# Three-image pipelining of the tail of a four-layer image kernel, with one elementwise sum on GpSimd

**Trace summary.** The page is one execution under the profiler, slowest core; times in us unless marked ns, Lnnn a source line. Parts: engine busy times, 40 slices in busy tenths (PEclk is TensorE's granted clock), DMA queues, the critical chain, the costliest instruction groups (busy, mean ns, idle before and its releaser), DMA issues.

```text
span 4094.7 us, 90050 instructions
## 1 busy us (share of the span) xinstructions
PE 3356.9 (82%) x32900; PEld 1228.3 (30%) x32900; DVE 2880.7 (70%) x3545; ACT 1850.5 (45%) x2702; POOL 2218.6 (54%) x1099
## 2 busy tenths in 40 slices
PE   5669999389999999999999999999996467667444
PEld 2334444112122222222222222222221446555433
DVE  3643455389989899899899999899997464642034
ACT  0125655345555455555455555455552445553010
POOL 0000000079999999999999999999996000000000
PEclk9889999689999999999999999999998677778555
DMA  6574887566666656666566666566665234435487
GB/s 161 130 166 92 183 174 165 143 146 145 154 147 150 144 138 150 149 151 150 136 147 150 151 150 148 137 146 151 153 153 124 68 112 121 121 83 126 97 212 207
DMA packets 495588, 586.47 MB, mean 143 GB/s; under 512 B 72354, under 2 KB 335138, under 8 KB 489819
## 3 DMA queue, kind: packets, MB, share of 16 engines
q1 hardware_dynamic: 484596, 563.66, 59.6%
q10 hardware_dynamic: 10560, 16.93, 1.7%
HBM read 409.91 MB, written 184.54 MB: 145 GB/s over the span
## 4 chain that ended last, share of the span: by engine, by line
PE 30%; issue 28%; POOL 28%; DVE 5%; DMA 4%; ACT 4%; SPq 1%; ACTq 0%; POOLq 0%; DVEq 0%
POOL arena L1128 26%; PE ps L597 7%; PE ps L556 6%; PE ps L604 4%; PE ps L668 3%; ACT arena L887 2%; DMA arena<-l_dram 2%; PE ps L754 2%; POOL arena L1116 2%; PE ps L776 2%; DVE arena L1468 1%; PE ps L849 1%; PE ps L650 1%; DVE arena L1497 1%; PE ps L825 1%
## 5 line engine op out<-in xcount | busy, mean ns | idle before, releaser
L1422 DVE TENSOR_TENSOR arena<-ps,arena 128x1024 f32<-128x1024 f32 x1792 | 2107.4, 1220 | 204.0 <-PE ps L650 172.5
L1128 POOL TENSOR_TENSOR arena<-arena 128x1024 f32<-128x1024 f32 x896 | 1931.9, 2195 | 556.0 <-ACT arena L990 556.0
L668 PE MATMUL ps<-arena,w_mix 128*32 128x512 f32 x10752 | 1438.1, 607 | 79.4 <-POOL arena L1128 79.4
L990 ACT ACTIVATE arena<-ps 128x1024 f32<-128x1024 f32 x896 | 918.9, 1026 | 1025.4 <-PE ps L660 1014.6
L650 PE MATMUL ps<-arena,sel 48*128 48x512 bf16 x3584 | 702.0, 385 | 24.5 <-issue 15.2
L650 PEld LDWEIGHTS ps<-arena,sel 48*128 48x128 bf16 x3584 | 190.1, 93 | 944.9 <-issue 936.5
L660 PE MATMUL ps<-norms,opw 57*128 57x512 bf16 x1792 | 348.2, 384 | 49.1 <-ACT arena L922 17.5
L556 PE MATMUL ps<-arena,w_conv 32*32 32x512 f32 x9216 | 349.7, 657 | 43.4 <-issue 32.9
L668 PEld LDWEIGHTS ps<-arena,w_mix 128*32 128x32 f32 x10752 | 214.2, 108 | 467.5 <-issue 467.5
L1143 POOL COPY arena<-arena 32x130 f32<-32x130 f32 x32 | 9.3, 291 | 585.1 <-DVE arena L1470 584.1
L887 ACT ACTIVATE arena<-arena,nmr,rstd 128x128 f32<-128x128 f32 x768 | 301.1, 482 | 12.0 <-DVE nmr L1181 12.0
(11 more groups left out here) (151 smaller groups left out, 2168.1 us busy)
## 6 DMA issues: line engine op xcount, KB each, us to landing
arena<-pad SPq DMA_DIRECT2D x768, 260.0 KB, 7.7
split_dram<-arena SPq DMA_DIRECT2D x64, 768.0 KB, 3.6
arena<-split_dram SPq DMA_DIRECT2D x1536, 32.0 KB, 3.0
x_dram<-arena SPq DMA_DIRECT2D x16, 2048.0 KB, 7.0
l_dram<-arena SPq DMA_DIRECT2D x128, 256.0 KB, 4.6
arena<-x_dram SPq DMA_DIRECT2D x16, 2048.0 KB, 13.0
arena<-l_dram SPq DMA_DIRECT2D x32, 1024.0 KB, 17.1
pad<-arena SPq DMA_DIRECT2D x8, 2080.0 KB, 16.4
```

Source lines behind the costliest of these rows:

```text
L668: m = pe.matmul(ps[C * g:C * g + C, SUM + chunk % 2, :], w_mix[:, s, :], ring[:, (first + g // 2) % size, NPX * (g % 2):NPX * (g % 2) + NP ...
L990: nc.scalar.activation(ring_p[:, slot, :], ps[:, POOL_BANK:POOL_BANK + 2, :].rearrange("p a n -> p (a n)"), ACT.Tanh).then_inc(tanh_p, 1)
L1128: nc.gpsimd.tensor_tensor(slot, slot, pixels(chunk % 2, SPREAD[n // 2], n % 2), ALU.mult).then_inc(prod_p, 1)
L1422: nc.vector.tensor_tensor(slot, weights, pixels(par, ONCE[n // 2], n % 2), ALU.mult).then_inc(prod_d, 1)
```

**Starting point.**

| | before |
|---|---|
| time, median of 3 runs | 4096.14 us (4093.57 to 4103.01) |
| profiled execution: its time, its span | 4096.5 us, 4094.7 us |
| TensorE clock granted, mean | 0.901 |
| TensorE busy | 3356.9 us (82%) |
| VectorE busy | 2880.7 us (70%) |
| ScalarE busy | 1850.5 us (45%) |
| GpSimd busy | 2218.6 us (54%) |

**Computes.**

```python
x = x + _L0_conv_ref(_gn(x), ...)   # 3x3 convolution, batch norm, relu, circular filters
x = x + _L1_conv_ref(_gn(x), ...)   # tanh operator from channel norms, applied to 3x3 patches
x = x + _L2_conv_ref(_gn(x), ...)   # attention
x = x + _L3_conv_ref(_gn(x), ...)   # spectral product times a wrapped 3x3 convolution
...
def _L2_conv_ref(x, gate_w, gate_b):
    x_gray = jnp.mean(x, axis=1, keepdims=True)
    dog = _conv(x_gray, gk1, pad) - _conv(x_gray, gk2, pad)
    gx, gy = _conv(dog, sobel_x, 1), _conv(dog, sobel_y, 1)
    mag = jnp.sqrt(gx * gx + gy * gy + 1e-06)
    att = jax.nn.sigmoid(mag * gate_w[0] + gate_b[0])
    return x * (1.0 + ALPHA * att)
...
def _L3_conv_ref(c, w1r, w1i, w2r, w2i, conv_w, conv_b):
    g = _global_transform(c, w1, w2)          # rfft2, 16 modes of each axis mixed over channels, irfft2
    l = _local_transform(c, conv_w, conv_b)   # 3x3, wrapped
    return g * l
```

**Modification.** The tail loops are reordered. An iteration t now works on three images: t (gating, gn3, row and column transforms, bands), t+1 (gn2's normalisation and the attention map) and t+2 (statistics of gn2). x of an image has three tiles instead of two; the gated values are written over the normalised ones in `xn3`, which loses its two padding columns; gn2 and gn3 have separate slots for scale and shift. The sum of x and layer 1's result moves from VectorE to GpSimd. The convolution of image t-1 is cut into four pieces of taps for each half and set between the gray sums and between the row transforms. The loads of image 0 are issued in the last chunk of layer 1. The weights of the spectral product are loaded once image 6's bands and row transforms are done. Small scratch tiles of the batch norm share memory with others. The diff, cut to its core:

```diff
-        rstd = sb("rstd", [P, 2, C])
-        nmr = sb("nmr", [P, 2, C])
+        rstd = sb("rstd", [P, 4, C])
+        nmr = sb("nmr", [P, 4, C])
...
-        xd = [planes(8192), planes(0)]
-        ld = [planes(12288), planes(4096)]
-        xn3 = [planes(16384, PW), planes(20544, PW)]
-        cpad = [part(24704 + XSPAN * n, XSPAN).rearrange("p (r w) -> p r w", w=PW) for n in range(2)]
-        lo3 = part(33544, 2 * G * NPX).rearrange("p (a g n) -> p a g n", a=2, g=G)
-        z = part(37640, C * 2 * KX).rearrange("p (c r x) -> p c r x", c=C, r=2)
+        xd = [planes(8192), planes(0), planes(4096)]
+        ld = [planes(16384), planes(28996)]
+        xn3 = [planes(12288), planes(20480)]
+        cpad = [part(24576 + XSPAN * n, XSPAN).rearrange("p (r w) -> p r w", w=PW) for n in range(2)]
+        lo3 = part(33416, 2 * G * NPX).rearrange("p (a g n) -> p a g n", a=2, g=G)
+        z = part(37512, C * 2 * KX).rearrange("p (c r x) -> p c r x", c=C, r=2)
...
-            def tail_in(t):
-                sp.dma_start(xd[t % 2], x1_dram[t]).then_inc(xd_loaded[t % 2], 16)
-                rows_in(ld[t % 2], image(l1_dram, t), ld_loaded[t % 2])
+            def x1_in(t):
+                sp.dma_start(xd[t % 3], x1_dram[t]).then_inc(xd_loaded[t % 3], 16)
+
+            def l1_in(t):
+                rows_in(ld[t == 1], image(l1_dram, t), ld_loaded[t % 2])
...
+                if n + 1 == B * CHUNKS:
+                    l1_in(0)
+                    x1_in(0)
...
-            tail_in(0)
-            tail_in(1)
+            l1_in(1)
+            x1_in(1)
+            x1_in(2)
...
+            sp.wait_ge(x2_done, 4)
+            l1_in(2)
             for t in range(B):
-                par = t % 2
-                if t >= 2:
-                    bands_out(t - 2, 0)
                 sp.wait_ge(x3_done, 4 * (t + 1))
-                sp.dma_start(x3_dram[t], xd[par]).then_inc(x3_stored[par], 16)
-                if t >= 2:
-                    bands_out(t - 2, 1)
-                if t + 2 < B:
+                sp.dma_start(x3_dram[t], xd[t % 3]).then_inc(x3_stored[t % 3], 16)
+                if t >= 1:
+                    bands_out(t - 1, 0)
+                if t + 3 < B:
+                    sp.wait_ge(x2_done, 4 * (t + 3))
+                    l1_in(t + 3)
+                if t >= 1:
+                    bands_out(t - 1, 1)
+                if t + 3 < B:
                     sp.wait_ge(gn3.out, 4 * (t + 1))
-                    sp.wait_ge(x3_stored[par], 16 * (t // 2 + 1))
-                    tail_in(t + 2)
-
-            sp.wait_ge(x3_stored[0], 16 * (B // 2))
-            sp.wait_ge(gn3.out, 4 * (B - 1))
+                    sp.wait_ge(x3_stored[t % 3], 16 * (t // 3 + 1))
+                    x1_in(t + 3)
+
+            sp.wait_ge(x3_stored[(B - 2) % 3], 16 * ((B - 2) // 3 + 1))
+            sp.wait_ge(bands_ready, B - 1)
+            sp.wait_ge(dfth_mm, 4 * (B - 1))
...
-                    after(pe, att_tanh, t)
+                    after(pe, sob_sq, t)
...
-            def conv3(t, half):
-
-                if half == 0:
-                    pe.wait_ge(halo_ready, t + 1)
-                after(pe, conv3_evac, 2 * t + half)
-                conv(w_conv3, cpad[t % 2], half, 0).then_inc(conv3_mm, 1)
+            def conv3(t, half, taps):
+
+                if taps[0] == 0:
+                    if half == 0:
+                        pe.wait_ge(halo_ready, t + 1)
+                    after(pe, conv3_evac, 2 * t + half)
+                m = conv(w_conv3, cpad[t % 2], half, 0, taps)
+                if taps[-1] == TAPS - 1:
+                    m.then_inc(conv3_mm, 1)
 
             pe.wait_ge(w3_loaded, 16 * 3 * G)
             pe.wait_ge(shift_loaded, 32)
             pe.wait_ge(sum_evac, START + EVAC_CREDIT + B * CHUNKS)
-            for t in range(B + 2):
-                if t >= 2:
-                    conv3(t - 2, 0)
-                if t < B:
-                    group_means(gn2, t)
-                    group_vars(gn2, t)
+            TAP_PARTS = ((0, 1), (2, 3), (4, 5), (6, 7, 8))
+            for t in range(-2, B + 1):
                 for n in range(4):
-                    if 1 <= t <= B:
-                        dft_rows(t - 1, n)
-                    if t < B and n:
-                        gray_sum(t, n - 1)
-                if t < B:
-                    gray_sum(t, 3)
-                if 1 <= t <= B:
-                    dft_columns(t - 1)
-                if t < B:
-                    blur(t)
-                    sobel(t)
-                if t >= 2:
-                    conv3(t - 2, 1)
-                if t < B:
+                    if 0 <= t + 1 < B:
+                        gray_sum(t + 1, n)
+                    if t >= 1:
+                        conv3(t - 1, 0, TAP_PARTS[n])
+                if 0 <= t + 1 < B:
+                    blur(t + 1)
+                if 0 <= t < B:
                     after(pe, dftw_copy, 3 * t)
                     group_means(gn3, t)
+                if 0 <= t + 1 < B:
+                    sobel(t + 1)
+                if 0 <= t < B:
                     group_vars(gn3, t)
+                for n in range(4):
+                    if t >= 1:
+                        conv3(t - 1, 1, TAP_PARTS[n])
+                    if 0 <= t < B:
+                        dft_rows(t, n)
+                    if t + 2 < B:
+                        if n == 2:
+                            group_means(gn2, t + 2)
+                        if n == 3:
+                            group_vars(gn2, t + 2)
+                if 0 <= t < B:
+                    if t + 2 < B:
+                        pe.wait_ge(gn2.shifted, t + 3)
+                    dft_columns(t)
...
-            for t in range(B + 2):
-                if t < B:
-                    group_root(gn2, t)
-                    after(act, bands_ready, t - 1)
-                    after(act, dfth_mm, 4 * (t - 1))
-                for q in range(4):
-                    if t < B:
-                        normalise(gn2, t, q, xn3[t % 2], xd[t % 2])
-                    if 1 <= t <= B:
-                        dft_out(t - 1, q)
-                if t < B:
-                    act.wait_ge(gray_mm, t + 1)
+            for t in range(-2, B + 1):
+                if 0 <= t + 1 < B:
+                    after(act, bands_ready, t)
+                    after(act, dfth_mm, 4 * t)
+                    for q in range(4):
+                        normalise(gn2, t + 1, q, xn3[(t + 1) % 2], xd[(t + 1) % 3])
+                    act.wait_ge(gray_mm, t + 2)
                     nc.scalar.copy(gray[:, 2:W + 2], ps[:, 5, 0:W]).then_inc(gray_done, 1)
-                if t >= 2:
-                    conv3_out(t - 2, 0)
-                if t < B:
-                    act.wait_ge(dog_mm, t + 1)
+                if t >= 1:
+                    conv3_out(t - 1, 0)
+                if 0 <= t + 1 < B:
+                    act.wait_ge(dog_mm, t + 2)
                     nc.scalar.copy(dog[:, 1:W + 1], ps[:, 5, W:2 * W]).then_inc(dog_copy, 1)
-                    act.wait_ge(sob_mm, t + 1)
+                    act.wait_ge(sob_mm, t + 2)
+                    after(act, gain_done, t + 1)
                     nc.scalar.activation(r2[:, :], ps[:, 5, 2 * W:3 * W], ACT.Square)
                     nc.scalar.activation(rn[:, :], ps[:, 5, 3 * W:4 * W], ACT.Square).then_inc(sob_sq, 1)
-                    act.wait_ge(mag_sum, t + 1)
+                if 0 <= t < B:
+                    group_root(gn3, t)
+                if 0 <= t + 1 < B:
+                    act.wait_ge(mag_sum, t + 2)
                     nc.scalar.activation(rn[:, :], ra[:, :], ACT.Sqrt).then_inc(mag_root, 1)
-                    act.wait_ge(mag_root, t + 1)
+                for q in range(4):
+                    if 0 <= t < B:
+                        normalise(gn3, t, q, xn3[t % 2], xd[t % 3])
+                        if q:
+                            dft_out(t, q - 1)
+                if 0 <= t + 1 < B:
+                    act.wait_ge(mag_root, t + 2)
                     nc.scalar.activation(r2[:, :], rn[:, :], ACT.Tanh, scale=gate_h[:, 0:1], bias=gate_h[:, 1:2]).then_inc(att_tanh, 1)
-                if 1 <= t <= B:
-                    spectrum(t - 1)
-                if t >= 2:
-                    conv3_out(t - 2, 1)
-                if t < B:
-                    group_root(gn3, t)
-                    act.wait_ge(att_mul, 4 * (t + 1))
-                    for q in range(4):
-                        normalise(gn3, t, q, xn3[t % 2], xd[t % 2])
+                if t + 2 < B:
+                    group_root(gn2, t + 2)
+                if 0 <= t < B:
+                    dft_out(t, 3)
+                if t >= 1:
+                    conv3_out(t - 1, 1)
+                if 0 <= t < B:
+                    spectrum(t)
...
+            def quarter(tile, q):
+                return tile[:, QC * q:QC * q + QC, :]
+
+            def tail_sum(i):
+
+                tile, l1 = xd[i % 3], ld[i == 1]
```

(139 more changed lines are left out.)

**Outcome.** Faster: a run takes 1.7% less time than it did.

| | before | changed |
|---|---|---|
| time, median | 4099.58 us (4 runs) | 4028.97 us (4 runs, 4021.63 to 4031.34) |
| ratio to before | 1 | 0.9825 (95%: 0.9804 to 0.9846) |
| profiled execution: time, span | 4096.5, 4094.7 us | 4031.34, 4029.5 us |
| TensorE clock granted, mean | 0.901 | 0.909 |
| GpSimd busy | 2218.6 us | 2344.2 us |

The account below looks back on a forecast made before the run. The tail was taken as bound by an engine-to-engine chain within one image; savings of 90 us in seven steps, 8 in the last, 11 at the first load and 10 at the end, together 119 us, gave 3978 us (3938 to 4025).

Parts of the forecast that it names:

- The cause of the gain: Tail: the next image's gn2 normalisation and attention map run beside this image's gating; seven steps save 90 us.
- the rival for the gain: Tail, from a follow-up: convolution one image behind, in pieces, fills TensorE's gaps; step near 65 us; no chance given.
- The forecast chain: Tail, per image in series: gray sums and half a convolution, gn3 statistics, normalisation, gn2's variance, transposes; 58 us.
- The cost of a step: Tail, from one image to the next: 58 us instead of 70.9, over seven steps; the last 8 us shorter.
- The first term: TensorE after the transposes: gray sums 9.5 us and half a convolution 11 us, together 20.5 us.
- The third term: gn3 normalisation with three copies of row transforms, 14.3 us, then about 7 us until gn2's variance is through.
- The second term: gn3 statistics round up to the normalisation: 8 us, 4.6 before, since blur, Sobel and an eviction stand between.
- The lead-in: Before the first transposes: early first load saves, second image's load and sum now precede the first gating; 11 us credited.
- The sum on GpSimd: Tail: the change takes the sum of x and layer 1's result from VectorE; no separate size given.
- The end of the tail: From the last transpose to the spectral product, 41.2 us before: one half convolution less saves 10 us.
- The strongest way to the other side: Tail: x's load waits behind the second convolution half's store; load, sum, statistics chain, 72 us an image, 4105 us; slower 0.03.

**Why the prediction was right in direction and too large.**

**The cause of the gain: right.** The kernel got faster (ratio 0.9825, 0.9804 to 0.9846) because one image's gating and statistics on VectorE now run beside the next image's gn2 normalisation on ScalarE and its gray sums on TensorE. Before, VectorE waited in every image for the gradient squares at the end of that chain. The idle time of VectorE in front of the magnitude, which those squares release, all eight images, in groups by line: first the kernel before, then the changed one.

```profile
L1447 DVE SCALAR_TENSOR_TENSOR ra<-r,rn 128x128 f32<-128x128 f32 x8 | 2.3, 293 | 186.9 <-ACT rn L1056 186.9
```

```profile
L1499 DVE SCALAR_TENSOR_TENSOR ra<-r,rn 128x128 f32<-128x128 f32 x8 | 2.7, 335 | 18.6 <-ACT rn L1073 18.6
```

With a wait added that makes ScalarE start that normalisation only after gating and statistics, and nothing else undone, the kernel took 4104.9 us (ratio to before 1.0006, 0.9997 to 1.0016): the whole gain is gone. VectorE's waits did not vanish, they moved: a step of the new order has one of 13.1 us before gn3's means and two, of 11.2 and 4.5 us, before gn2's.

The convolution's new place is the rival for the gain. In the trace before, both halves already ran beside the chain, one next to the gating and one next to gn3's normalisation, and the transposes waited for ScalarE:

```profile
3432.31 12.30 PE L556 MATMUL ps<-arena,w_conv 32*32 32x512 f32 x288
...
3446.11 7.86 DVE L1468 STREAM_TRANSPOSE arena<-arena 128x4096 f32<-128x4096 f32 x1 [1.89 <-ACT arena L887]
...
3480.11 9.75 PE L556 MATMUL ps<-arena,w_conv 32*32 32x512 f32 x288
...
3483.44 4.63 DVE L1453 TENSOR_TENSOR arena<-arena,ra 128x1024 f32<-128x1024 f32 x4
```

In the new order the first half stands inside the chain, between the gray sums. Moving it therefore took nothing off the chain. No run has the overlap with the convolution in its old place.

The forecast chain (gray sums and half a convolution, gn3's statistics round, normalisation, gn2's variance, transposes) is the one that the trace shows.

**The cost of a step: the step that failed.** The forecast added up one image's chain to 58 us in place of 70.9; the full steps took 65.0 us. Seven steps were to save 98 us and saved 58.6, which is most of what the forecast had too much; the largest single part of it is the place of the halo copies, some 23 us. Term by term, for one image of the trace after:

| us | forecast | measured |
|---|---|---|
| transposes' end to last piece of the first convolution half | 20.5 | 27.2 |
| from there to the gn3 normalisation | 8 | 5.7 |
| normalisation to the next transposes | 21.3 | 23.8 |
| transposes | 8 | 8.2 |

The first term is 6.7 us too small. It had only TensorE's busy time in it. It left out the 3.3 us before the first quarter is normalised, and it took the halo copies as free; TensorE sat idle for them for 2.9 us. They are on the critical path now: they run while VectorE gates, took 1.1 to 1.2 us each instead of 0.29, and held back the first convolution piece and, behind it in TensorE's order, the gray sums. With VectorE made to wait for the copies, they took 0.29 us, the term fell to 24.0 us, the step to 61.6 us and the kernel to 4001.0 us. With the first half of the convolution put whole behind the gray sums and the copies left slow, the term was 24.3 us and the kernel took 3996.6 us. The seven steps together became 22.8 us shorter in the first case and 29.9 us in the second, so the halo's place cost about 23 us; the second also saves by not cutting the half (9.75 us in one piece, 11.6 in four).

The third term is 2.5 us too small. The forecast took 14.3 us for the normalisation with three copies of row transforms, as if these copies never had to wait. ScalarE waited 0.3 and 2.3 us for them, since the row transforms stand behind convolution pieces in TensorE's order. The second term was 2.3 us too large.

**TensorE's clock after a wait.** TensorE works at the lower of its two levels (1.2 of 2.4 GHz) after some of its waits for ScalarE. Stretches of one step in the trace after (columns: busy us of each engine, granted clock, DMA share, GB/s):

```profile
3404.70:3412.70 8.00, 5.50 (x82) 3.86 (x80) 7.13 (x36) 6.92 (x20) 0.00 (x0) 0.84 0.95 208
3412.70:3416.80 4.10, 4.10 (x66) 1.06 (x65) 0.00 (x0) 3.67 (x9) 0.00 (x0) 0.50 1.21 202
3416.80:3430.00 13.20, 12.35 (x219) 8.71 (x216) 1.74 (x9) 7.91 (x15) 0.00 (x0) 1.00 0.26 44
3430.00:3441.60 11.60, 2.12 (x128) 2.02 (x129) 11.56 (x8) 6.27 (x15) 3.06 (x3) 0.52 0.69 182
3441.60:3445.40 3.80, 3.78 (x16) 3.48 (x16) 3.80 (x4) 3.80 (x11) 3.67 (x4) 0.50 0.67 280
```

The first gray quarter after 9.3 us of idleness took 3.78 us at a clock of 0.50, the later ones 2.05 us at 1.00; a convolution piece 4.08 us against 2.35. In the first term this explains little of the miss: four gray sums took 9.9 us and four pieces 11.6, against 9.5 and 11 in the forecast, whose figures were means of a trace with both levels in it. In the third term it shows more. With the wait added that holds the normalisation behind the gating, the first row transform ran at a granted clock of 1.00 instead of 0.57, ScalarE waited 1.1 us for the copies instead of 2.6, and the term was 22.3 us instead of 23.8:

```profile
3536.85 2.00 PE L766 MATMUL ps<-k,arena 128*128 128x64 f32 x16 [2.51 <-ACT arena L908]
```

In the changed kernel's step the same transform took 3.27 us. No run took the lower clock away by itself, so its share of the whole chain is not shown.

**The lead-in: wrong.** For the time from layer 1's last product to the first large transpose I credited 11 us net, the early first load less the second image's load and sum, and got 1.3 us. The load itself was worth more than that: with it put back behind layer 1 the lead-in was 24.6 us longer and the kernel took 4049.1 us. But the new order wants the second image loaded, summed and measured before the first may be gated. Counted from that last product, the first image's gain map was ready 27.2 us earlier than before (40.8 instead of 68.0 us); then the gating waited 17.9 us for the second image, where it had not waited at all, and from the gating to the transposes it took 40.7 us instead of 32.5, because gn3's normalisation now has the row transforms' copies in it and the transposes wait behind gn2's variance for the third image. In the timeline after, GpSimd waits for the second image's x, and VectorE's small instructions run beside GpSimd's sum of the third image:

```profile
3167.10 9.30 POOL L1172 TENSOR_TENSOR arena<-arena 128x1024 f32<-128x1024 f32 x4 [19.80 <-DMA arena<-x_dram]
...
3182.93 9.23 POOL L1172 TENSOR_TENSOR arena<-arena 128x1024 f32<-128x1024 f32 x4 [6.53 <-DMA arena<-l_dram]
3183.96 0.19 DVE L1202 COPY mu<-ps 128x32 f32<-128x32 f32 x1 [1.15 <-PE ps L551]
3184.18 3.43 DVE L1205 TENSOR_TENSOR dev<-st,mu 128x32 f32<-128x32 f32 x2
3187.65 2.30 DVE L1207 TENSOR_TENSOR dev<-dev 128x64 f32<-128x64 f32 x1
3189.98 2.38 DVE L1210 SCALAR_TENSOR_TENSOR dev<-dev,st 128x32 f32<-128x32 f32 x2
```

The last three lines are five instructions. They took 8.1 us where the same five took 0.9 us for the image before, when GpSimd was idle. With the sum back on VectorE they were fast again and the lead-in was 3.2 us shorter.

**The sum on GpSimd: nothing gained.** The forecast counted it as work taken off VectorE; VectorE had idle time in the step anyway. Back on VectorE, with all else of the change kept, the kernel took 4019.9 us (ratio 0.9815, 0.9791 to 0.9839, against 0.9825), the steps stayed at 65 us.

**The end of the tail: right.** 10 us were forecast for the half convolution less between the last transposes and the spectral product; 9.6 us came. That the two are so close is partly luck: the half that went had taken 12.6 us there, but the two that stay start 1.5 us later, behind the halo copies, and take 1.5 us longer. The last step was 52.4 us where 50 were forecast, with one copy shut out for 9.05 us; it took 48.6 us in two of the other kernels, where all eight copies took 1.2 us there. The strongest way to the other side that was named, a chain through the load of x at 72 us an image, did not occur: in the full steps GpSimd's sum follows its halo copies at once, with no wait for a load.

**What to carry to other kernels.**

When an order of work is changed so that engines overlap, look at which pairs of instructions now run beside each other, above all VectorE instructions with two SBUF inputs and GpSimd, and at what small work on GpSimd stands in front of an in-order queue elsewhere. A piece of work that depends on a late input should stand behind the work that does not, even where cutting it into pieces seems to fill gaps; a wait that keeps two engines apart can make the kernel faster. A chain should be summed from the moment its first input exists, with the first quarter's time in it, and not from busy times.

**What the runs showed of the hardware.**

- VectorE and GpSimd shut each other out for whole instructions. Eight halo copies of 0.29 us took 1.1 to 1.2 us each beside eight gating instructions of 1.22 us, one copy for each; in three of the traces one copy took 9.04 to 9.05 us, through all eight (copies alone took 0.29 us, and so did all eight in each image where VectorE was made to wait for them). Beside the batch statistics, which read one input, copies took 0.29 us. In layer 1, where VectorE's product reads PSUM and SBUF, it took 1.22 us beside GpSimd's 2.19 us. The Trainium skill, page "SBUF — State Buffer", section "SBUF: two separate sides", says that the shared pair of ports is an exclusive lock for the whole instruction, taken also by a VectorE instruction with two SBUF inputs against a GpSimd one that reads SBUF; these traces agree: a copy beside gating instructions lasted about one of them (1.2 us) or all eight (9.05 us).
- Who gets in first is not fixed: the same eight copies met the same eight instructions one for one in six images, and in the seventh the first copy took 9.05 us and the other seven 0.29 us each.
- Two long streams slow each other: with the halo copies made first, four of VectorE's additions met four of GpSimd's and took 11.1 us instead of 4.6, GpSimd's 13.2 instead of 9.3.
- The small side loses most. VectorE's gating instructions grew from 1.22 to 1.27 and 1.29 us on average (multiplications, additions), while its 128x32 instructions beside GpSimd's sum took up to 2.37 us instead of 0.2.
